# ScalarE copies the attention mask into PSUM for all 32 transposed score tiles of a batch, and TensorE adds it for none

## The chip, the cores and the metric

The kernel runs on one core of a Trainium2 chip. The time is the device time of one launch in microseconds (us), the median of several runs. Engines are named as the profile names them: PE is TensorE, with its weight loads shown apart as PEld; ACT is ScalarE, DVE is VectorE, POOL is GpSimd, and SP is the engine that issues most of the DMAs.

## The reference

A graph-attention layer with a residual and a layer norm, for 16 batches of 512 nodes, 256 features and 8 heads of 32:

```
scores = einsum('bhnd,bhmd->bhnm', x @ Wq, x @ Wk) / sqrt(32)
scores = where(adj, scores, -inf)
attn   = softmax(scores, axis=-1)
out    = relu(einsum('bhnm,bhmd->bhnd', attn, x @ Wv)) @ Wo
result = layernorm(x + out)
```

The mask `adj` (512 by 512 for each batch) is the same for all 8 heads. Everything is float32.

## The kernel before

Each batch has 32 score tiles of 128x512: 8 heads in two groups of 4 (g = 0 and 1), times 4 row blocks t. Tile number n runs over group, then row block, then head, so tiles 0 to 15 are group 0.

Every score tile is computed twice. Line 411 gives a tile of S (rows are queries), and DVE adds the mask to it and takes the row maximum (line 665). Line 428 gives a tile of S^T (rows are keys), to which the mask has to be added too; ACT then takes the exponential of it out of PSUM (line 570). The row maximum is subtracted inside the S^T matmul: it is one more row of the packed operand `q_pack`. So the maxima of a group must travel from DVE to PE (transposed on line 499), to ACT (line 603, `copy_max`) and by a DMA on SP (line 353, `q_pack<-q_pack`) before the group's first S^T tile can run. The packed operands themselves come the same way: PE projects (line 478), ACT rounds (`hi`, line 593), DVE takes the rest (`lo`, line 679), and SP lays them out in six DMAs for each group (line 346).

The S^T tiles take three PSUM banks in turn (`ps_st`). The transposed mask is added in one of two ways. For a *seeded* tile ACT copies the mask into the bank first (line 580, `seed`), and the matmul accumulates on it. For a tile that isn't seeded the matmul starts the bank anew, and a second matmul of the mask with a bf16 identity (line 432) adds the mask behind it. The table `SEEDED` names the tiles, modulo 8. A seeded S^T matmul waits for its seed; an unseeded one waits only until the exponential of three tiles before has emptied the bank.

The order is written out by hand. A period of the program has 32 positions. At position p PE issues the S^T tile p + 8 of the batch and the S tile p of the next batch, and then the jobs that the table `EXTRA` has for that position; from position 24 on, the S^T tiles are those of the next batch. ACT issues the exponential of tile p + 8, then the seed of tile p + 10 if there is one, then its own table's jobs (`SCALAR_EXTRA`). Each engine works strictly in its order. Periods 2 to 11 are a loop of five iterations with two periods each; the others are written out.

The lines that matter:

```
SEEDED = (0, 1, 2, 3, 4, 5)
AHEAD = 2
ST_BANKS = 3
def seeds_before(n):
    return sum(i % (2 * NT) in SEEDED for i in range(n))
```

and, of ACT's table, the jobs that follow the positions where the change adds a copy: (4, two mask_t copies), (12, hi_q), (14, hi_k), (20, v and a row of the norm), (28, a row and hi_q), (30, evac), (31, hi_k).

Of the kernel before, what the change touches and what calls it, by code (L numbers as in the profile page):

```python
# [28 lines left out]
SLOTS = 4  # L29


SEEDED = (0, 1, 2, 3, 4, 5)
AHEAD = 2
ST_BANKS = 3
WARM_UP = 20
# [122 lines left out]
def graph_attention(nc, x, adj, wq, wk, wv, wo, out):  # L158
    with ExitStack() as ctx:
# [112 lines left out]
        def seeds_before(n):  # L272

            return sum(i % (2 * NT) in SEEDED for i in range(n))

# [543 lines left out]
```

## Time and profile before

| what | value |
|---|---|
| median of 3 runs | 837.85 us (832.65 to 843.09) |
| the profiled execution | 836.02 us, span of its instructions 834.2 us |
| mean granted TensorE clock | 0.947 of full |
| PE busy | 744.1 us, 89% |
| PEld busy | 436.7 us, 52% |
| ACT busy | 632.0 us, 76% |
| DVE busy | 568.9 us, 68% |
| POOL busy | 534.1 us, 64% |
| chain that ended last, by engine | PE 59%, DMA 17%, ACT 8%, issue 7%, DVE 7% |

Busy shares are means over the whole span. The kernel has a start, some 14 periods of about 46 to 51 us that are alike, and an end without S tiles, so a share says little of where one engine holds up another; for that the rows of one period are read.

### The profile page before, as it was taken

Reading aid. Unit: us, or ns where it says so; the run is one execution under the profiler, and the core shown is the slowest. Engines: PE = TensorE matmul, PEld = TensorE weight load, DVE = VectorE, ACT = ScalarE, POOL = GpSimd, SP = SyncE. Lnnn points to the kernel's source line nnn. Section 1 sums busy time; section 2 is a strip of 40 time slices with the busy share of each in tenths; the row PEclk is TensorE's granted clock in tenths of the full one; section 3 lists DMA queues with packets and bytes.
Section 4 is the critical chain, followed back from the end, with each engine's and each line's share of the span. In section 5 each row is a group of like instructions: output and inputs, shape, how many; then the busy total and the mean of one; then the engine's idle time right before and its main releaser. Section 6 shows DMA issues by size and latency. Waiting matters only on the chain.

```text
span 834.2 us, 15044 instructions
## 1 busy us (share of the span) xinstructions
PE 744.1 (89%) x3963; PEld 436.7 (52%) x4024; DVE 568.9 (68%) x1477; ACT 632.0 (76%) x1220; POOL 534.1 (64%) x430
## 2 busy tenths in 40 slices
PE   6659999899998999989997999989899999999883
PEld 5335556465554655545554556555455655555422
DVE  3557678587866868576885868667685868787412
ACT  3128888788887888768887887868888878888860
POOL 3005658587683859668584867847595785859641
PEclk8669999999999999999999999989999999999976
DMA  7994939496874949578593958669394967842101
GB/s 185 123 134 83 145 86 138 96 146 95 142 113 117 136 103 145 81 132 122 128 137 93 145 84 159 88 137 131 110 137 69 173 78 153 114 94 33 52 24 52
DMA packets 63290, 94.15 MB, mean 113 GB/s; under 512 B 4769, under 2 KB 30369, under 8 KB 63233
## 3 DMA queue, kind: packets, MB, share of 16 engines
q1 hardware_dynamic: 62144, 92.49, 65.6%
q10 hardware_dynamic: 1088, 1.05, 0.4%
q14 instruction: 41, 0.33, 0.2%
q8 instruction: 17, 0.28, 0.2%
HBM read 34.60 MB, written 8.39 MB: 52 GB/s over the span
## 4 chain that ended last, share of the span: by engine, by line
PE 59%; DMA 17%; ACT 8%; issue 7%; DVE 7%; SPq 0%; POOL 0%; ACTq 0%; DVEq 0%; POOLq 0%
DMA q_pack<-q_pack 15%; PE ps_st L428 12%; PE ps_pv L444 12%; PE ps_s L411 11%; PE ps_short L478 8%; PE ps_short L519 7%; PE ps_short L457 4%; ACT probs_t L570 3%; DVE ps_s L665 3%; ACT ps_st L580 2%; PE ps_short L467 2%; DMA k_pack<-lo_k 1%; PE ps_st L432 1%; PE ps_short L499 1%; ACT q_pack L603 1%
## 5 line engine op out<-in xcount | busy, mean ns | idle before, releaser
L665 DVE CUSTOM_DVE_ANT_0 ps_s<-ps_s,mask 128x512 f32<-128x512 f32 x512 | 351.7, 700 | 186.0 <-PE ps_s L411 165.7
L570 ACT ACTIVATE probs_t<-ps_st 128x512 f32<-128x512 f32 x512 | 306.3, 607 | 127.3 <-PE ps_st L428 122.2
L774 POOL TENSOR_TENSOR probs_sum<-probs_sum,probs_t 128x512 f32<-128x512 f32 x248 | 315.7, 1304 | 5.8 <-ACT probs_t L570 1.2
L428 PE MATMUL ps_st<-q_pack,k_pack 97*128 97x512 f32 x512 | 232.9, 457 | 39.5 <-DMA q_pack<-q_pack 30.8
L411 PE MATMUL ps_s<-k_pack,q_pack 96*128 96x512 f32 x512 | 236.3, 463 | 11.3 <-DVE row_max L665 6.7
L580 ACT CAST ps_st<-mask_t 128x512 f32<-128x512 bf16 x384 | 231.5, 603 | 2.0
L774 POOL TENSOR_TENSOR probs_sum<-probs_t 128x512 f32<-128x512 f32 x124 | 154.6, 1278 | 65.7 <-ACT probs_t L570 65.7
L428 PEld LDWEIGHTS ps_st<-q_pack,k_pack 97*128 97x128 f32 x512 | 98.5, 193 | 140.1 <-issue 63.6
L785 POOL TENSOR_TENSOR attn_t<-attn_t,inv_t 128x512 f32<-128x512 f32 x32 | 40.9, 1278 | 186.5 <-DVE inv_t L706 177.8
L444 PE MATMUL ps_pv<-probs_t,v_sb 128*32 128x512 f32 x1024 | 137.3, 633 | 0.0
L411 PEld LDWEIGHTS ps_s<-k_pack,q_pack 96*128 96x128 f32 x512 | 101.9, 199 | 36.0 <-DVE row_max L665 20.8
L519 PE MATMUL ps_short<-w_o,attn_t 128*128 128x256 f32 x256 | 67.8, 401 | 9.3 <-DVE x_lo L673 5.7
L665 DVE DVE_READ_ACCUMULATOR2_ANT row_max<- 128x1 f32 x512 | 71.7, 140 | 0.0
L519 PEld LDWEIGHTS ps_short<-w_o,attn_t 128*128 128x128 f32 x256 | 50.3, 200 | 22.8 <-DVE x_lo L673 10.4
L444 PEld LDWEIGHTS ps_pv<-probs_t,v_sb 128*32 128x32 f32 x1024 | 24.5, 112 | 51.9 <-issue 41.1
L620 ACT ACTIVATE y<-y,shift,rstd 128x256 f32<-128x256 f32 x64 | 38.5, 607 | 16.3 <-DVE shift L730 16.3
L688 DVE TENSOR_SCALAR mask<-adj_in 128x512 bf16<-128x512 int32 x64 | 49.9, 782 | 0.7 <-DMA adj_in<-in_adj 0.7
L780 POOL TENSOR_TENSOR rstd<-var_eps,minus_half 128x4 f32<-128x4 f32 x16 | 16.3, 1020 | 35.4 <-DVE var_eps L726 35.3
L491 PE MATMUL ps_short<-w_hi_v,x_hi 128*128 128x256 f32 x128 | 36.2, 283 | 1.0 <-DVE x_lo L673 1.0
L491 PE MATMUL ps_short<-w_lo_v,x_hi 128*128 128x256 f32 x128 | 36.1, 282 | 0.0
L491 PE MATMUL ps_short<-w_hi_v,x_lo 128*128 128x256 f32 x128 | 36.1, 282 | 0.0
L609 ACT COPY mask_t<-ps_short 128x512 bf16<-128x512 bf16 x64 | 35.0, 615 | 0.0
(100 smaller groups left out, 808.5 us busy)
## 6 DMA issues: line engine op xcount, KB each, us to landing
adj_in<-in_adj SPq DMA_DIRECT2D x32, 512.0 KB, 7.2
q_pack<-hi_q SPq DMA_DIRECT2D x64, 256.0 KB, 6.1
k_pack<-hi_k SPq DMA_DIRECT2D x64, 256.0 KB, 8.7
q_pack<-lo_q SPq DMA_DIRECT2D x32, 256.0 KB, 5.8
k_pack<-lo_k SPq DMA_DIRECT2D x32, 256.0 KB, 11.0
y<-in_x SPq DMA_DIRECT2D x16, 512.0 KB, 3.7
out<-y SPq DMA_DIRECT2D x16, 512.0 KB, 3.0
x_in<-in_x SPq DMA_DIRECT2D x30, 256.0 KB, 3.6
```

Source lines behind the costliest of these rows:

```text
L411: pe.matmul(ps_s[n % 2][:, :], q_pack[b.parity][0:ROWS, g * HG + i, t * P:(t + 1) * P], k_pack[b.parity][0:ROWS, g * HG + i, :], start=Tru ...
L428: mm = pe.matmul(bank[:, :], k_pack[b.parity][0:ROWS + 1, g * HG + i, t * P:(t + 1) * P], q_pack[b.parity][0:ROWS + 1, g * HG + i, :], sta ...
L444: mm = pe.matmul(ps_pv[i * DK:(i + 1) * DK, :], v_sb[b.parity][:, t, h * DK:(h + 1) * DK], probs_t[:, slot_of(g, t), i, :], start=(t == 0) ...
L478: mm = pe.matmul(bank[:, :], w[n][:, k, cols], xt[b.parity][:, k, :], start=(k == 0 and i == 0), stop=(k == KT - 1 and i == 2))
L491: mm = pe.matmul(bank[:, i * D:(i + 1) * D], xt[b.parity][:, k, at], w["v"][:, k, :], start=(k == 0 and p == 0), stop=(k == KT - 1 and p = ...
L519: mm = pe.matmul(bank[:, i * D:(i + 1) * D], attn_t[g][:, t * P:(t + 1) * P], w_o[:, g, :], start=(g == 0), stop=(g == G - 1))
L570: act.activation(probs_t[:, slot_of(g, t), i, :], ps_st[n % ST_BANKS][:, :], ACT.Exp, scale=SCALE).then_inc(probs_ready, 1)
L580: act.copy(ps_st[n % ST_BANKS][:, :], mask_t[b.parity][:, place(n)[1], :]).then_inc(mask_seeded, 1)
L665: dve.tensor_tensor_reduce(ps_s[n % 2][:, :], ps_s[n % 2][:, :], mask[b.parity][:, t, :], 1.0, -3.0e38, ALU.add, ALU.max, row_max[b.parity ...
L688: dve.tensor_scalar(mask[b.parity][:, t, :], adj_in[:, t % 2, :], 0, MASKED, ALU.is_equal, ALU.mult).then_inc(mask_made, 1)
L774: ins = pool.tensor_tensor(probs_sum[g][:, i, :], so_far[:, i, :], probs_t[:, slot_of(g, t), i, :], ALU.add)
L785: pool.tensor_tensor(attn_t[g][:, :], attn_t[g][:, :], inv_t[:, :], ALU.mult).then_inc(attn_ready, 1)
```

## The change

The table `SEEDED` grows from six of each eight tiles to all eight, so that ACT copies the mask for 32 tiles of a batch and not 24. The branch of `scores_transposed` with the second matmul (line 432) is never taken.

```
-SEEDED = (0, 1, 2, 3, 4, 5)
+SEEDED = (0, 1, 2, 3, 4, 5, 6, 7)
```

DVE, POOL and SP keep every instruction and its place. Three places show what moves on ACT and PE.

ACT at position 4 of the period of batch 0. `ps_st` are the banks of S^T, `probs_t` the exponentials, `mask_t1` the next batch's mask. Before:

```order
L570 ACTIVATE probs_t<-ps_st0 128x512 [waits scores_t_ready]
L608 REGISTER_ALU [waits scores_t_ready]
L609 COPY mask_t1<-ps_short1 128x512 [waits mask_t_ready] x2
L569 REGISTER_ALU
L570 ACTIVATE probs_t<-ps_st1 128x512 [waits scores_t_ready]
L569 REGISTER_ALU
L570 ACTIVATE probs_t<-ps_st2 128x512 [waits scores_t_ready]
L580 CAST ps_st1<-mask_t0 128x512 [waits probs_ready]
```

With the change:

```order
L570 ACTIVATE probs_t<-ps_st0 128x512 [waits scores_t_ready]
L580 CAST ps_st2<-mask_t0 128x512 [waits probs_ready]
L608 REGISTER_ALU [waits scores_t_ready]
L609 COPY mask_t1<-ps_short1 128x512 [waits mask_t_ready] x2
L569 REGISTER_ALU
L570 ACTIVATE probs_t<-ps_st1 128x512 [waits scores_t_ready]
L580 CAST ps_st0<-mask_t0 128x512 [waits probs_ready]
L569 REGISTER_ALU
L570 ACTIVATE probs_t<-ps_st2 128x512 [waits scores_t_ready]
L580 CAST ps_st1<-mask_t0 128x512 [waits probs_ready]
```

The first exponential shown is that of tile 12. The seed of tile 14 comes in ahead of the two mask copies, and the seed of tile 15 behind them and behind the exponential of tile 13.

PE at positions 6 and 7 of the next period, where tiles 14 and 15 of S^T stand. Before:

```order
L428 MATMUL ps_st2<-q_pack1,k_pack1 128x512 [waits probs_ready]
L432 MATMUL ps_st2<-mask_t1,ident_bf 128x512
L411 MATMUL ps_s0<-k_pack0,q_pack0 128x512 [waits max_done]
L428 MATMUL ps_st0<-q_pack1,k_pack1 128x512 [waits probs_ready]
L432 MATMUL ps_st0<-mask_t1,ident_bf 128x512
L411 MATMUL ps_s1<-k_pack0,q_pack0 128x512 [waits max_done]
L519 MATMUL ps_short0<-w_o,attn_t0 128x256 [waits w_o_loaded,attn_ready]
```

With the change:

```order
L428 MATMUL ps_st2<-q_pack1,k_pack1 128x512 [waits mask_seeded]
L411 MATMUL ps_s0<-k_pack0,q_pack0 128x512 [waits max_done]
L428 MATMUL ps_st0<-q_pack1,k_pack1 128x512 [waits mask_seeded]
L411 MATMUL ps_s1<-k_pack0,q_pack0 128x512 [waits max_done]
L519 MATMUL ps_short0<-w_o,attn_t0 128x256 [waits w_o_loaded,attn_ready]
```

Two mask matmuls are gone, and both S^T matmuls now wait for ACT's seed and not for an exponential.

ACT at positions 28 to 30 of the period of batch 0, where the tiles are already those of batch 1 (`hi_q1` is the rounded projection, `attn_t1` the evacuated product of line 615). Before:

```order
L570 ACTIVATE probs_t<-ps_st1 128x512 [waits scores_t_ready]
L620 ACTIVATE y<-y,shift,rstd 128x256
L592 REGISTER_ALU [waits packs_laid11]
L593 CAST hi_q1<-ps_short0 128x512 [waits qk_ready]
L569 REGISTER_ALU
L570 ACTIVATE probs_t<-ps_st2 128x512 [waits scores_t_ready]
L569 REGISTER_ALU
L570 ACTIVATE probs_t<-ps_st0 128x512 [waits scores_t_ready]
L580 CAST ps_st2<-mask_t1 128x512 [waits probs_ready]
L613 REGISTER_ALU
L615 ACTIVATE attn_t1<-ps_pv 128x512 [waits out_ready,pv_ready]
```

With the change:

```order
L570 ACTIVATE probs_t<-ps_st1 128x512 [waits scores_t_ready]
L580 CAST ps_st0<-mask_t1 128x512 [waits probs_ready]
L620 ACTIVATE y<-y,shift,rstd 128x256
L592 REGISTER_ALU [waits packs_laid11]
L593 CAST hi_q1<-ps_short0 128x512 [waits qk_ready]
L569 REGISTER_ALU
L570 ACTIVATE probs_t<-ps_st2 128x512 [waits scores_t_ready]
L580 CAST ps_st1<-mask_t1 128x512 [waits probs_ready]
L569 REGISTER_ALU
L570 ACTIVATE probs_t<-ps_st0 128x512 [waits scores_t_ready]
L580 CAST ps_st2<-mask_t1 128x512 [waits probs_ready]
L613 REGISTER_ALU
```

The first row is the exponential of tile 4. Two seeds, of tiles 6 and 7, now stand ahead of the evacuation on line 615.

## Rows read from the trace of the kernel before

**Rows 1.** Page, part 1: busy time, share and instructions of each engine.

```profile
PE 744.1 (89%) x3963; PEld 436.7 (52%) x4024; DVE 568.9 (68%) x1477; ACT 632.0 (76%) x1220; POOL 534.1 (64%) x430
```

**Rows 2.** One period: stretch, length, busy of each engine, clock, DMA share, GB/s.

```profile
384.70:431.10 46.40, 43.93 (x248) 26.05 (x248) 35.59 (x93) 39.30 (x76) 34.17 (x28) 1.00 0.73 124
```

**Rows 3.** PE's waits from 96 to 768 us: total us, times, longest.

```profile
PE ps_st L428 <- DMA q_pack<-q_pack: 24.1, 14, 2.3
PE ps_short L467 <- DVE den_t L694: 11.6, 4, 3.9
```

**Rows 4.** The chain that ended last: start us, us, what.

```profile
413.44 0.23 PE ps_st L432
...
431.12 8.46 DMA q_pack<-q_pack
...
577.19 7.93 DMA q_pack<-q_pack
```

**Rows 5.** SP's timeline, first pack DMA of group 0 in two periods: start, us, engine.

```profile
424.91 0.56 SPq L346 DMA_DIRECT2D q_pack<-hi_q  x1
...
570.88 0.56 SPq L346 DMA_DIRECT2D q_pack<-hi_q  x1
```

**Rows 6.** Stretches of 1 us around these two issues, columns as in Rows 2.

```profile
425.00:426.00 1.00, 1.00 (x6) 0.44 (x5) 1.00 (x4) 1.00 (x3) 0.36 (x1) 1.00 0.44 162
...
571.00:572.00 1.00, 1.00 (x7) 0.46 (x5) 0.77 (x3) 1.00 (x4) 0.00 (x0) 1.00 0.00 0
```

**Rows 7.** Page, part 5: groups by line, columns busy us, mean ns, idle before.

```profile
L580 ACT CAST ps_st<-mask_t 128x512 f32<-128x512 bf16 x384 | 231.5, 603 | 2.0
...
L432 PE MATMUL ps_st<-mask_t,ident_bf 128*128 128x512 bf16 x67 | 27.2, 405 | 0.0
```

**Rows 8.** ACT's timeline, positions 4 to 6: start us, us, engine, line.

```profile
410.99 0.61 ACT L570 ACTIVATE probs_t<-ps_st 128x512 f32<-128x512 f32 x1
411.48 1.09 ACT L609 COPY mask_t<-ps_short 128x512 bf16<-128x512 bf16 x2
412.42 1.18 ACT L570 ACTIVATE probs_t<-ps_st 128x512 f32<-128x512 f32 x2
413.50 0.59 ACT L580 CAST ps_st<-mask_t 128x512 f32<-128x512 bf16 x1
```

**Rows 9.** PE's timeline, tile 15 of S^T at position 7.

```profile
413.04 0.40 PE L428 MATMUL ps_st<-q_pack,k_pack 97*128 97x512 f32 x1
```

**Rows 10.** ACT's timeline, positions 28 to 31.

```profile
398.95 0.61 ACT L570 ACTIVATE probs_t<-ps_st 128x512 f32<-128x512 f32 x1
...
400.50 1.31 ACT L570 ACTIVATE probs_t<-ps_st 128x512 f32<-128x512 f32 x2
...
402.21 0.60 ACT L615 ACTIVATE attn_t<-ps_pv 128x512 f32<-128x512 f32 x1
...
403.69 0.61 ACT L593 CAST hi_k<-ps_short 128x512 fp32r<-128x512 f32 x1
```

**Rows 11.** PE's timeline, position 0: tile 8 of S^T and the product with V.

```profile
402.62 0.40 PE L428 MATMUL ps_st<-q_pack,k_pack 97*128 97x512 f32 x1
...
403.34 1.07 PE L444 MATMUL ps_pv<-probs_t,v_sb 128*32 128x512 f32 x8
```

**Rows 12.** DVE's timeline: position 1 of an ordinary period, then a loop's back edge.

```profile
406.12 0.70 DVE L665 CUSTOM_DVE_ANT_0 ps_s<-ps_s,mask 128x512 f32<-128x512 f32 x1 [0.43 <-PE ps_s L411]
...
450.86 0.69 DVE L679 TENSOR_TENSOR lo_k<-ps_short,hi_k 128x512 fp32r<-128x512 f32 x1 [0.81 <-ACT hi_k L593]
454.30 0.70 DVE L665 CUSTOM_DVE_ANT_0 ps_s<-ps_s,mask 128x512 f32<-128x512 f32 x1 [2.75 <-PE ps_short L499]
```

**Rows 13.** ACT's hi_q at position 12, then DVE's lo_q at position 13.

```profile
423.25 0.61 ACT L593 CAST hi_q<-ps_short 128x512 fp32r<-128x512 f32 x1
...
424.12 0.69 DVE L679 TENSOR_TENSOR lo_q<-ps_short,hi_q 128x512 fp32r<-128x512 f32 x1
```

**Rows 14.** PE's waits from 768 us to the end, as in Rows 3.

```profile
PE ps_st L428 <- ACT ps_st L580: 5.8, 9, 1.3
```

## The prediction

> **What bounds the kernel now.** I read the busy shares first, and they are the trap here. PE is busy for 89% of the span and ACT for 76% [rows 1], so it looks as if work should go from PE to ACT. The stretches of single periods say the same: ACT is busy for 39.3 us of a period of 46.4 [rows 2]. These are means. What counts is which wait ends last at each place, so I went on to PE's waits and to the chain.
>
> PE's waits name one place first: the first S^T tile of a batch, at position 24, waits for the DMA that brings the row maxima, 14 times for 24.1 us, so 1.7 us in each period [rows 3]. That DMA is issued at 431.12 and lands 8.46 us later, at 439.58 [rows 4]. It is only a few KB; it is slow because it stands in the queue behind the six pack transfers of the same group, the first of which SP issues at 424.91, as soon as DVE has made `lo_q` [rows 5, 13]. So the clock that paces a period is: `lo_q` at position 13, then 439.58 - 424.91 = 14.67 us of transfers, then position 24, then PE's own chain from position 24 through the period's end to position 13 again. In another period the same distance is 577.19 + 7.93 - 570.88 = 14.24 us [rows 4, 5]. The difference of 0.43 us shows in the DMA share: at 571 us the engines stand idle, while at 425 us they are still at 0.44 with the end of the earlier pack [rows 6]. The landing follows `lo_q`, except for some 0.4 us in such periods.
>
> Hence a rule for costing: what PE gains or loses between positions 14 and 23 hides behind the transfers, up to the 1.7 us that PE waits there. What it gains or loses between position 24 and position 13 moves the end.
>
> **What the change removes.** 8 mask matmuls in each batch, 128 in all; the chain shows one at 0.23 us [rows 4]. (The group's row has 67 of them, since records are missing, and its mean of 405 ns overlaps the next matmul [rows 7].) 128 x 0.23 = 29 us of PE. Four of each eight stand at positions 14, 15, 22 and 23, under the transfers, and are worth nothing. The other four, at 6, 7, 30 and 31, are worth at most 4 x 0.23 x 16 = 15 us.
>
> **What it adds.** 128 copies on ACT. One lasts 603 ns [rows 7], but from start to start ACT's instructions are 0.47 to 0.49 us apart when nothing holds them (410.99 to 411.48; two mask copies in 0.94) [rows 8]. I take 0.49, so 8 x 0.49 = 3.9 us in each batch and 63 us in all.
>
> **What it makes wait.** A tile 6 or 7 modulo 8 needed only that its bank was empty, and could run three tiles ahead of ACT. Now its seed must be done, and the seed stands on ACT behind the exponential of two tiles before. Four places, by replaying the rows with the new copies in their order:
>
> *Positions 4 to 7, tiles 14 and 15.* The exponential of tile 12 starts at 410.99 [rows 8]. Then: seed 14 at 411.48, two mask copies from 411.97, exponential 13 at 412.91, seed 15 at 413.40, done 0.60 later at 414.00. PE ran tile 15 at 413.04 [rows 9]. It is 0.96 us late, of which 0.23 comes back from its own mask matmul. What stands behind it in PE's order (S, the output projection, pV, the projections of q and k) is PE work without a gap up to `lo_q`. Cost: 0.73 us.
>
> *Positions 28 to 0, tiles 6 and 7 of the next batch.* ACT goes from the exponential of tile 4 at 398.95 with hardly a gap [rows 10]. With two more copies the seed of tile 8 is the eighth instruction, at 398.95 + 7 x 0.49 = 402.38, done at 402.98; PE ran that tile at 402.62 [rows 11], so it is 0.36 late. Evacuation (402.21 before) starts at 402.87 and ends at 403.47, and the product with V (403.34 before) follows the S tile behind tile 8 at some 403.6. Cost: 0.3 us, the two mask matmuls already counted. Behind it, `hi_k` (403.69) comes 0.7 late and so does DVE's `lo_k`; there DVE's second maximum of the next period still waits 0.43 us for PE [rows 12], so I add nothing for it.
>
> *The same place at a loop's back edge*, four times in the run. DVE ends the loop's body with `lo_k`, already 0.81 us late for ACT, and starts the next period 2.75 us after its end [rows 12]; PE's transposes wait for what follows, 11.6 us in 4 times [rows 3]. Here the delay of `hi_k`, two copies or 1.0 us, passes whole. Cost: 1.0 in place of 0.3.
>
> *Positions 12 and 13, tile 22.* Its seed comes ahead of `hi_q`, which moves from 423.25 to 423.74 and ends at 424.35; `lo_q` started at 424.12 [rows 13]. Cost: 0.23 us, and straight into the transfers. The seeds of tiles 23, 30 and 31 hold PE by up to 1 us, but inside the 1.7 us of wait: nothing.
>
> **The sum.** An ordinary period: 0.73 + 0.3 + 0.23 = 1.3 us. Fifteen of them: 19.5. Back edges: 4 x 0.7 = 2.8. Off: some seven periods absorb 0.4 us of DMA backlog, 2.8. The end, without S tiles, is already paced by ACT (PE waits nine times for a seed, 5.8 us [rows 14]); three pairs of tiles there at 2 x 0.49 less one mask matmul of 0.23 are 2.3. Together 22 us. The profiled execution took 836.02 us, so 858; it lies 1.8 us under the median of the three runs, well inside their spread of 10. I predict **858 us**, 2.4% above the median.
>
> What no row shows is how much of a late seed passes on, since no seed of such a tile exists yet. From below it is bounded by nothing passing and all four mask matmuls coming back: 836 - 15 = 821. From above all copies pass: 836 + 63 = 899. The replay lies nearest to the rows themselves, so I keep it.
>
> **The rivals.**
> *Forecast, slower by some 22 us (0.59).* For it: ACT is without a gap at all four places. Spread 846 to 872.
>
> *The lateness is absorbed (0.24).* PE's wait for the maxima is 1.7 us per period, the delay 1.3. If the landing hangs on the DMA engines (a share of 0.73 over the period [rows 2]) more than on `lo_q`, the delay goes into that wait, and only the end's 2.3 us and a few tenths per period are left: 834 to 846. Against it: the share of 0.00 at 571 us, and a distance from `lo_q` that varies by only 0.4 us.
>
> *Faster (0.09).* ACT's gaps elsewhere let it run ahead, so that the seeds of tiles 6, 7, 14 and 15 are done when PE comes. It decides when PE has no wait for a seed at position 7. Then PE's 4 x 0.23 us per batch come back: 821. If the landing came earlier as well, all 29 us: 807. Against it: ACT can't run ahead, as an exponential waits for its own S^T tile, and the seed stands behind it.
> The Trainium skill (Perfetto Trace Analysis, section Identifying the Most-Contended Engine) calls the engine with the highest occupancy the one to optimise first and takes occupancy as a fair measure for ScalarE; by that ACT, at 39.3 + 3.9 = 43.2 of 46.4 us, has room, and the sum would be the 821 of this rival and not 858. The rows of single places disagree with the mean, and I follow the rows.
>
> *ACT paces everything (0.07).* Fewer gaps let every copy pass on, up to 63 us: 875 to 899. Against it: ACT waits for PE for 7 us of each period even now, and catches up there.
>
> *The change does not do what it says (0.01):* the order shows each copy and no mask matmul.
>
> **Range and chances.** Below 834 lies the faster rival, above 874 the last; together with the edges of the others that is about 2 in 10, so 834 to 874. A measurement of this kernel can tell about 2% from no change, which is 17 us. The forecast is beyond that in some seven of ten of its cases, 0.59 x 0.75 = 0.44, and with the last rival 0.52 for slower. Within 2%: the rest of the forecast and the absorbed case, 0.39. Faster: 0.09.
>
> **What would show it.** Right: at position 7 PE waits nearly 1 us for a seed; the distance from the landing to `lo_q` grows by about 1 us, that from `lo_q` to the landing stays at 14.2 to 14.7; the back edges grow by 1 us; ACT is busy for some 43 us of each period. Wrong: PE's wait at position 24 shrinks to near zero while periods stay at 46 to 49 us (absorbed), or no wait for seeds at 6 and 7 (faster), or ACT without gaps throughout (last rival).

## The result, and the profile after

The changed kernel takes **873.43 us** (median of 4 runs, 872.04 to 878.98), the kernel before 837.44 us beside it. The ratio is 1.044, with a 95% interval of 1.0373 to 1.0508: **slower by some 36 us**, where 22 were forecast. The direction was right, the size was not. The ratios here and below are estimated from runs in the faster of two states alone (left out are, among others, one run of 986 us with copies in batches 1 to 13 and one of 1729 us of the kernel before), so they need not be those of the two medians.

The profiled execution of the changed kernel took 878.98 us, with a span of 877.2; it is the slowest of the four, so against [rows 1 to 14] it shows 43 us and not 36. The page, part 1 and the two groups of part 5 that the change touches:

```profile
PE 750.1 (86%) x3896; PEld 433.1 (49%) x3896; DVE 580.3 (66%) x1477; ACT 692.8 (79%) x1348; POOL 533.7 (61%) x430
...
L580 ACT CAST ps_st<-mask_t 128x512 f32<-128x512 bf16 x512 | 315.7, 617 | 2.0
L428 PE MATMUL ps_st<-q_pack,k_pack 97*128 97x512 f32 x512 | 249.8, 489 | 72.5 <-ACT ps_st L580 54.7
```

ACT is busy for 61 us more than in [rows 1], and for only 79% of the span. PE stood idle for 72.5 us ahead of its S^T matmuls, 54.7 of them for a seed. PE's waits from 96 to 768 us (total, times, longest), as in [rows 3]:

```profile
PE ps_st L428 <- ACT ps_st L580: 37.4, 66, 1.2
PE ps_short L467 <- DVE den_t L694: 19.4, 4, 5.0
PE ps_st L428 <- DMA q_pack<-q_pack: 9.3, 12, 1.9
```

Three things moved. The seeds are now PE's longest wait. The wait for the row maxima fell from 24.1 us in 14 waits to 9.3 in 12, as PE now comes late to it. And the four waits for DVE at the loop's back edges rose from 11.6 to 19.4 us.

The chain that ended last, by engine:

```profile
ACT 36%; PE 29%; issue 14%; DMA 14%; DVE 4%; ACTq 1%; SPq 1%; DVEq 0%; POOL 0%; POOLq 0%
```

PE was 59% of it before and ACT 8%. The row maxima's DMA is issued twice in each period (at positions 1 and 17), so its issues on SP cut the two executions into the same pieces; a piece is called a half below. Summed by the stages of the forecast:

| stretch of the profiled execution | before, us | after, us | difference | forecast |
|---|---|---|---|---|
| start, to position 17 of the period of batch 1 | 142.29 | 150.71 | +8.4 | +2.6 |
| 12 periods: four halves with a back edge | 110.0 | 119.9 | +9.9 | +4.0 |
| 12 periods: the other 20 halves | 466.9 | 482.8 | +15.9 | +11.6 |
| the rest, to the end | 115.0 | 123.8 | +8.8 | +3.6 |
| sum | 834.2 | 877.2 | +43.0 | +21.8 |

(The forecast's column is its own sum spread out: 1.3 us for each ordinary period, 1.0 for a back edge, less 2.8 for the absorbed backlog, and 2.3 for the end.) No row of the table came out below its forecast. The experiments ask why.

### The profile page after: what moved, and what is told of

Same layout as the page of the kernel before. It is cut to its first block, busy times and chain, and to the rows that moved or that the text cites. A ratio compares the mean times of both kernels' runs of the same rounds, so it can differ in the third digit from the quotient of the medians.

```text
span 877.2 us, 14790 instructions
## 1 busy us (share of the span) xinstructions
PE 750.1 (86%) x3896; PEld 433.1 (49%) x3896; DVE 580.3 (66%) x1477; ACT 692.8 (79%) x1348; POOL 533.7 (61%) x430
## 4 chain that ended last, share of the span: by engine, by line
ACT 36%; PE 29%; issue 14%; DMA 14%; DVE 4%; ACTq 1%; SPq 1%; DVEq 0%; POOL 0%; POOLq 0%
ACT probs_t L570 14%; DMA q_pack<-q_pack 12%; ACT ps_st L580 10%; PE ps_pv L444 9%; PE ps_st L428 7%; PE ps_short L519 5%; PE ps_s L411 3%; ACT mask_t L609 3%; DVE ps_s L665 2%; PE ps_short L467 2%; ACT hi_k L593 2%; ACT hi_q L593 2%; ACT attn_t L615 2%; DMA k_pack<-lo_k 1%; ACT y L620 1%
## 5 line engine op out<-in xcount | busy, mean ns | idle before, releaser
L570 ACT ACTIVATE probs_t<-ps_st 128x512 f32<-128x512 f32 x512 | 315.3, 616 | 114.3 <-PE ps_st L428 111.9
L580 ACT CAST ps_st<-mask_t 128x512 f32<-128x512 bf16 x512 | 315.7, 617 | 2.0
L428 PE MATMUL ps_st<-q_pack,k_pack 97*128 97x512 f32 x512 | 249.8, 489 | 72.5 <-ACT ps_st L580 54.7
L411 PE MATMUL ps_s<-k_pack,q_pack 96*128 96x512 f32 x512 | 216.0, 424 | 8.2 <-DVE row_max L665 4.3
L688 DVE TENSOR_SCALAR mask<-adj_in 128x512 bf16<-128x512 int32 x64 | 57.4, 900 | 0.0
L467 PE MATMUL ps_short<-ident,x_in 128*128 128x128 f32 x120 | 21.1, 303 | 20.3 <-DVE den_t L694 19.4
```

The source lines that it names most:

```text
L411: pe.matmul(ps_s[n % 2][:, :], q_pack[b.parity][0:ROWS, g * HG + i, t * P:(t + 1) * P], k_pack[b.parity][0:ROWS, g * HG + i, :], start=Tru ...
L428: mm = pe.matmul(bank[:, :], k_pack[b.parity][0:ROWS + 1, g * HG + i, t * P:(t + 1) * P], q_pack[b.parity][0:ROWS + 1, g * HG + i, :], sta ...
L570: act.activation(probs_t[:, slot_of(g, t), i, :], ps_st[n % ST_BANKS][:, :], ACT.Exp, scale=SCALE).then_inc(probs_ready, 1)
L580: act.copy(ps_st[n % ST_BANKS][:, :], mask_t[b.parity][:, place(n)[1], :]).then_inc(mask_seeded, 1)
L688: dve.tensor_scalar(mask[b.parity][:, t, :], adj_in[:, t % 2, :], 0, MASKED, ALU.is_equal, ALU.mult).then_inc(mask_made, 1)
```

## The experiments

The medians of the kernels, and the ratio to the kernel before that ran beside them:

| kernel | median, us | ratio (95% interval) |
|---|---|---|
| copies added for tiles 6, 7 only | 857.47 | 1.0287 (1.0226 to 1.0348) |
| for tiles 14, 15 only | 854.79 | 1.0215 (1.0188 to 1.0242) |
| for tiles 22, 23 only | 848.94 | 1.015 (1.0121 to 1.0178) |
| for tiles 30, 31 only | 835.64 | 0.9977 (0.9944 to 1.001) |
| the change, two mask copies two positions later | 868.59 | 1.0369 (1.0302 to 1.0437) |
| the change, two loads later at back edges | 866.22 | 1.0316 (1.0232 to 1.04) |
| before, loop written out | 819.44 | 0.9794 (0.9728 to 0.9859) |
| the change, loop written out | 853.04 | 1.0179 (1.0111 to 1.0247) |
| written out, copies added in batches 0, 14, 15 | 838.64 | 1.0011 (0.998 to 1.0042) |
| written out, copies added in batches 1 to 13 | 838.89 | 1.0003 (0.9962 to 1.0044) |
| written out, tiles 30, 31 in all batches | 818.19 | 0.9746 (0.9671 to 0.9821) |
| written out, tiles 30, 31 in batches 0 to 12 | 814.36 | 0.9768 (0.97 to 0.9835) |

### Which of the four places costs

Each kernel adds the copies of one pair of tiles in each batch; of the first:

```
-SEEDED = (0, 1, 2, 3, 4, 5)
+SEEDED = tuple(n for n in range(TILES) if n - n // 8 * 8 < 6 or n in (6, 7))
-            return sum(i % (2 * NT) in SEEDED for i in range(n))
+            return sum(i % TILES in SEEDED for i in range(n))
```

Tiles 6 and 7:

> Only tiles 6 and 7 of the 32 are seeded besides those of before (one pair of the four). Theory of the places (what a late seed costs depends on what stands behind it): this pair delays the seed of tile 8, the evacuation and hi_k at the period's end, 0.3 us in each ordinary period, and at the four back edges of the loop, where DVE starts the next period only after lo_k, about 2 to 3 us each with the slower clock that follows a long gap of PE: in all 12 to 17 us over before. The gap of DVE at the back edges should be about 4.8 us here, as with the whole change, against 2.7 in three of four before. Rival, ACT's total (each copy passes on the same share wherever it stands): a quarter of the change's 36 us, 9 us.

Tiles 14 and 15:

> Only tiles 14 and 15 are seeded besides those of before. Theory of the places: the seed of tile 15 stands behind two mask copies and comes about 1.1 us late, and all PE work up to lo_q moves with it; 0.9 us in each of 15 periods, 13 to 15 us over before, the back edges as before. Rival, ACT's total: 9 us.

Tiles 22 and 23:

> Only tiles 22 and 23 are seeded besides those of before. Theory of the places: tile 22's copy pushes hi_q and so lo_q by 0.2 to 0.3 us, straight into the transfers; the rest hides under them: 3 to 5 us over before. Rival, ACT's total: 9 us.

Tiles 30 and 31:

> Only tiles 30 and 31 are seeded besides those of before. Theory of the places: PE waits up to 1 us for both seeds, but under the wait for the maxima, which only shrinks from 1.7 us: 0 to 2 us over before, what there is of it from the run's end. Rival, ACT's total: 9 us.

The medians lie 20, 18 and 12 us above the 837.21 beside them for the first three pairs, and 2 below for the last, whose interval holds no change. The rival, 9 us for each pair, falls. Tiles 30 and 31 came as expected, tiles 6 and 7 and tiles 14 and 15 some 3 us above their ranges, and tiles 22 and 23 cost more than twice theirs. They sum to 48 us, above the whole change (and to 42 with the lowest of the first kernel's four runs, 851.24 to 866.33 us): the places are not independent.

The pieces between SP's issues tell where. With tiles 6 and 7 alone an ordinary half that holds their place took 24.63 us for 24.34, so 0.29, the forecast's 0.3; but the four halves with a back edge took 30.91, 29.90, 30.39 and 31.59 for 27.78, 28.31, 26.80 and 27.10: 12.8 us in all, with gaps of DVE of 4.41 to 4.92 us there. With tiles 14 and 15 alone an ordinary half cost 0.94 where 0.73 was forecast. With tiles 22 and 23 alone `lo_q` came 0.30 late where 0.23 was forecast, and a period without disturbance was 46.65 us for 46.43. So these places were sized about right, and their excess is elsewhere: at the back edges, at the start and the end, and in halves where PE's clock fell: with tiles 22 and 23 alone it fell behind position 24 in 9 of the 12 middle periods (those of batches 2 to 13), and in 4 in the kernel before.

### The back edges

At a back edge of the changed kernel, DVE's timeline, then SP's (start us, us, engine, line, idle before in brackets):

```profile
473.30 0.69 DVE L679 TENSOR_TENSOR lo_k<-ps_short,hi_k 128x512 fp32r<-128x512 f32 x1 [1.31 <-ACT hi_k L593]
478.82 0.70 DVE L665 CUSTOM_DVE_ANT_0 ps_s<-ps_s,mask 128x512 f32<-128x512 f32 x1 [4.83 <-issue]
```

```profile
472.36 0.39 SPq L367 DMA_DIRECT2D y<-in_x  x1
473.07 0.38 SPq L363 DMA_DIRECT2D adj_in<-in_adj  x1
```

DVE ends the loop's body with `lo_k` and then stands for 4.83 us with nothing to wait for that the profile shows; in the row of the kernel before the gap was 2.75 [rows 12]. `lo_k` waits 1.31 us for `hi_k` and not 0.81, and so ends after SP has issued two loads of 512 KB each. In the kernel before, `lo_k` ends ahead of the second load's issue at three edges (at 451.55 for 451.70, by 0.15 to 0.27 us), with gaps of 2.63 to 2.75 us; at the fourth, the first in time, it ends 0.43 us behind it, and the gap is 4.19. While DVE stands, one packet of an instruction queue moves (part 3 of the view of DMAs, 474 to 479 us):

```profile
q14 instruction: 1, 0.01, 0.4%
```

My reading was that DVE's next instructions after the jump come by a transfer, and that this transfer stands behind the two loads. The test holds the loads at the back edge until DVE is through its first maximum:

```
                 wait_apart(sp, out_stored, b.count(16, 0), sp_passed)
+                if b.j is not None and b.off == 1:
+                    wait_apart(sp, max_done, b.plus(2).count(TILES, 1), sp_passed)
                 sp.dma_start(y[:, :, :], x_v[b.index]).then_inc(residual_loaded, 16)
```

> The changed kernel with its loop, and the loads of y and adj_in (512 KB each) at the loop's back edge held until DVE has done the first maximum behind it. Theory A: after the jump DVE's next instructions come by a transfer that stands behind these two loads; its gap falls from 4.8 to about 2.7 us, each of the four back edges shortens by 2 us or a little more, and the time is 863 to 867. Rival B: the gap is the jump's own, whatever the DMA engines carry: 4.8 us stays and the time is 872 to 876. Rival C: the loads come too late for the mask of position 6, and the time rises.

Measured: 866.22 us, 7.2 below the changed kernel's 873.43, as theory A had it. DVE's and SP's timelines at the same edge:

```profile
467.70 0.69 DVE L681 TENSOR_TENSOR lo_k<-ps_short,hi_k 128x512 fp32r<-128x512 f32 x1 [1.30 <-ACT hi_k L595]
471.01 0.70 DVE L667 CUSTOM_DVE_ANT_0 ps_s<-ps_s,mask 128x512 f32<-128x512 f32 x1 [2.61 <-PE ps_short L501]
```

```profile
472.02 0.38 SPq L369 DMA_DIRECT2D y<-in_x  x1
472.74 0.38 SPq L363 DMA_DIRECT2D adj_in<-in_adj  x1
```

`hi_k` is as late as before (1.30), but the gap is 2.61 us, and at the other three edges 2.62 to 2.66. So the loads in front make the gap 2 us longer; that is shown. What they hold up can be read from the instruction packet (8 KB) of the view above. Narrowed to 0.1 us, the view puts it between 476.5 and 476.6 us, 2.6 us behind the end of `lo_k`; in the kernel before it came at 451.9, and with the loads held at 468.7, both 0.4 us behind. At all twelve edges of these three kernels DVE starts 2.2 to 2.4 us after this packet begins: the gap is longer because the packet comes later. (For the shorter gaps the profile names PE's transposes, line 499 or 501, as what ended them; these end 0.36 to 2.85 us ahead of DVE's start at the twelve edges, so it isn't they that set it.) That fits the Trainium skill (Runtime: NRT & Kernel Launch, section Instruction fetch mechanics), by which a taken branch to a page that isn't held forces a fetch before the engine can go on. That the packet is DVE's is inferred from this constant distance; the queue's name doesn't say it. In the looped kernels of the single pairs the gap goes the same way: 2.64 to 2.87 us where `lo_k` ends ahead of the second load's issue, 3.35 to 4.92 where it ends behind it, and 2.98 where the two coincide.

The longer gap can have a second price. Stretches behind the same edge of the changed kernel (length, busy of PE, PEld, DVE, ACT, POOL with counts, granted clock, DMA share, GB/s):

```profile
476.00:479.00 3.00, 0.07 (x1) 0.00 (x0) 0.18 (x1) 0.58 (x1) 0.00 (x0) 1.00 0.23 87
...
483.00:487.00 4.00, 4.00 (x17) 3.02 (x16) 2.87 (x7) 3.89 (x9) 4.00 (x5) 0.50 0.69 152
```

PE does nothing for 3 us, and from 483 to 487 it works at a granted 0.50, so at the lower of its two levels, 1.2 GHz. In the kernel before, the stretch behind the edge after `lo_k` at 450.86 ran at 1.00:

```profile
458.00:462.00 4.00, 3.49 (x20) 2.25 (x18) 2.99 (x8) 4.00 (x9) 4.00 (x4) 1.00 0.70 152
```

This edge is the best case of the kernel before. Over the 12 us behind DVE's restart the granted clock was 0.72 at all four edges of the changed kernel, 0.86, 1.00, 1.00 and 0.72 in the kernel before, and 0.86, 0.86, 0.86 and 1.00 with the loads held. So the clock falls behind short gaps too, but less often or for less long.

### Without the loop

All periods were written out, in the kernel before and in the changed one:

```
-    for b in range(FIRST, LOOP_FROM):
+    for b in range(FIRST, LOOP_TO):
         period(Batch(b))
-    with eng.Fori(LOOP_FROM // 2, LOOP_TO // 2) as j:
-        for off in range(2):
-            period(Batch(off, j, LOOP_FROM // 2))
```

The kernel before:

> The kernel before with the loop of five iterations written out, all else the same. Theory of the back edges: the four gaps of DVE (2.7 to 4.2 us) go, so some 4 x 2.5 = 10 us come off, 828, if the written-out code starts without gaps of its own. Rival: the gap is there in straight code too (fetching instructions costs the same), then no change, 837.

The changed kernel:

> The changed kernel with the loop written out. Theory of the back edges: the four gaps of 4.8 us and the slow clock behind them go; what is left of the change's 36 us over the written-out kernel before is the ordinary periods, 15 x 1.5 = 22, and start and end: 25 to 30 us over before_flat. Rival, that the change costs the same wherever the loop is: 36 us over before_flat.

The loop costs 18 us in the kernel before (837.87 to 819.44), more than either theory had: so the jump itself is paid for, and not only the loads ahead of it. Written out, `lo_k` and the next maximum stand without a gap on DVE. The change on top of it costs 33.6 us, above the 25 to 30 I expected: the back edges are a part of the cost in the looped kernel, but by the medians the change is hardly cheaper without them. (By the profiled executions it costs 34.0 us written out and 43.0 looped, the latter in the slowest of its four runs.) Half-periods of the written-out pair (SP's issue to SP's issue): from position 1 to 17, 22.22 to 23.63 us, so +1.41; from 17 to 1, 23.65 to 24.48 in halves that nothing disturbs. The 12 middle periods together took 561.8 and 579.4 us, +17.6, or 1.47 each; the start +3.8; and from there to the end 112.9 and 125.4, +12.5, where 3.6 was forecast. Of the 17.6 us, 16.8 lie in the halves from position 1 to 17 and only 0.8 in the others, as the clock fell in five of these without the copies (halves of 25.35 to 25.92 us) and in one with them.

One thing stays open here: in the middle of the loop's body, where there is no jump, a half from position 17 to 1 takes 24.34 us in the kernel before and 23.6 or 24.16 written out. No run looked for its cause.

### Where the copies fall

The copies were then split by batch in the written-out kernel, which needs a count of the seeds by batch:

```
+def full(b):
+    return b in (0, 14, 15)
...
+        def is_seeded(b, n):
+            return full(b.off) or n % (2 * NT) in SEEDED
+
+        def seeds_before(b, n):
+            return sum(is_seeded(Batch(c), i) for c in range(b.off) for i in range(TILES)) + sum(
+                is_seeded(b, i) for i in range(n))
```

The other kernel has `return 0 < b < 14` in its place.

> Kernel before with its loop written out, and the eight extra copies only in batches 0, 14 and 15 (24 of the 128). Theory A: in the halves of a period in which no pack transfer stands ahead of the row maxima (positions 1 to 17 of the first period, the last two periods) PE has no wait of 1.7 us under which a late seed can hide, and every pair of tiles costs: about 3 us for each of these three halves, 3 to 4 us for the last half and the end, together 12 to 15 us over the 819.4 of the written-out kernel, so 831 to 835. Rival B: each batch costs the same, 33.6 / 16 = 2.1 us, so 3 x 2.1 = 6 us, 825 to 827.

> The complement: the loop written out, the extra copies only in batches 1 to 13 (104 of the 128). Theory A: ordinary periods cost some 1.5 us each, so 18 to 21 us over 819.4: 837 to 841. Rival B: 13 x 2.1 = 27 us: 846 to 848.

24 copies at the ends cost 19.2 us (838.64 against 819.44), and 104 in the middle 19.5 us (838.89). Rival B, the same for each batch, falls. Theory A had the middle right and the ends too small by 4. By pieces: the half of positions 1 to 17 of the first period took 23.77 us for 20.62, the two halves that follow position 1 of batch 14's period 23.49 for 20.51 and 23.87 for 20.50, and the remainder 52.44 for 48.85. That is 13.1 us, as theory A had it; 4.4 more were spent in the 12 middle periods, which hold no added copy and where the clock fell in 7 halves for 5 (below). The runs agree that part of the 19.2 us is clock: their median granted clock is 0.94 with the copies at the ends, 0.955 without any and 0.961 with those in the middle.

PE's waits from position 1 of batch 14's period to position 1 of batch 15's show why (735.2 to 782.56 us with the copies at the ends, then the same two halves, 726.94 to 767.95, of the written-out kernel before):

```profile
PE ps_st L433 <- ACT ps_st L585: 6.6, 14, 1.1
```

```profile
PE ps_st L425 <- ACT ps_st L577: 2.4, 7, 0.5
```

In these halves there are no pack transfers in front of the row maxima, as no further batch is projected, and no wait of 1.7 us for them: the view has no row of it. So nothing hides the seeds of tiles 22, 23, 30 and 31, which the forecast took for all but free in the periods. The clock adds to it: the first of the two halves ran at 1.00 (first row) and now at 0.93 (second).

```profile
726.94:747.45 20.51, 19.20 (x109) 10.10 (x108) 16.54 (x46) 17.41 (x34) 19.57 (x16) 1.00 0.62 78
```

```profile
735.20:758.69 23.49, 20.10 (x105) 10.20 (x104) 16.72 (x47) 19.56 (x38) 21.20 (x18) 0.93 0.54 68
```

### The mask copies ahead of tile 15's seed

The forecast's largest term rests on two mask copies that stand ahead of the seed of tile 15. Here they go to position 6, behind that seed:

```
-(4, "mask_t", 0, 1), (4, "mask_t", 1, 1), (9, "x_t", 1, 2),
+(6, "mask_t", 0, 1), (6, "mask_t", 1, 1), (9, "x_t", 1, 2),
```

> The changed kernel with ACT's first two mask_t copies moved from position 4 to position 6, behind the seed of tile 15. Theory of the places: that seed is then done 0.95 us earlier and PE hardly waits for it, so the 0.9 us of that place come back in each period: 12 to 14 us under the changed kernel, 860. A cost could come at position 8, where PE's output projection waits for the bank that these copies empty: up to 0.5 us a period back. Rival, ACT's total: the number of ACT's instructions is the same, so the time is: 873.

Measured: 868.59 us, so 4.8 came back, less than half of what I expected. An ordinary half of positions 1 to 17 fell from 23.51 to 23.01 us, so half of what this place costs, and PE's longest wait for a seed from 1.2 to 0.9 us. By the order, part of the lateness only moved: the exponential of tile 15 and the seed of tile 17 stand behind the mask copies now. PE's waits ahead of the output projection stayed at 4.5 us, so the cost that was expected there did not come. The mask copies sharpen the price of this place; they don't make it.

### A seed that splits PE's wait

Tiles 30 and 31 alone cost nothing in the first experiment. Written out, the same:

```
-SEEDED = (0, 1, 2, 3, 4, 5)
+SEEDED = tuple(n for n in range(TILES) if n - n // 8 * 8 < 6 or n in (30, 31))
```

> The loop written out, and copies added for tiles 30 and 31 only. Theory A: these two seeds hold PE inside its wait at position 24 and shorten its idle time there, so the clock falls less often behind it (four ordinary halves of 25.4 us in the written-out kernel become 23.7): 3 to 6 us gained, 1 to 2 lost at the end: 814 to 819. Rival B: no effect on the clock, 819 to 822.

The time is 818.19 us, 1.3 under the kernel without them; but inside, two things of 7 us cancel: SP issues the row maxima at position 17 of batch 13's period at 696.40 for 703.92 us, and this is lost again by the end. The gain is at position 24. PE's timeline there, without the added seeds and with them:

```profile
570.91 0.57 PE L425 MATMUL ps_st<-q_pack,k_pack 97*128 97x512 f32 x1 [1.58 <-DMA q_pack<-q_pack]
```

```profile
562.27 0.50 PE L425 MATMUL ps_st<-q_pack,k_pack 97*128 97x512 f32 x1 [0.58 <-ACT ps_st L577]
564.25 0.50 PE L425 MATMUL ps_st<-q_pack,k_pack 97*128 97x512 f32 x1 [0.53 <-ACT ps_st L577]
566.10 0.50 PE L425 MATMUL ps_st<-q_pack,k_pack 97*128 97x512 f32 x1 [0.40 <-DMA q_pack<-q_pack]
```

And the 3 us behind each (columns as above):

```profile
571.00:574.00 3.00, 3.00 (x14) 0.80 (x18) 0.76 (x2) 1.60 (x3) 2.86 (x3) 0.53 0.01 3
```

```profile
566.00:569.00 3.00, 2.90 (x20) 1.04 (x21) 0.76 (x2) 2.58 (x5) 2.86 (x4) 1.00 0.05 14
```

PE waits for about the same 1.5 us in both, once in one piece and once in three. Behind the one piece its clock was granted at 0.53, behind the three at 1.00. The whole half that holds this place, without and with the added seeds:

```profile
562.65:588.00 25.35, 23.72 (x126) 13.51 (x124) 15.80 (x40) 19.89 (x39) 13.29 (x12) 0.93 0.53 107
```

```profile
557.88:582.02 24.14, 22.30 (x126) 13.19 (x122) 16.27 (x40) 21.02 (x41) 13.51 (x12) 1.00 0.55 113
```

In the written-out kernel five halves of the 12 middle periods went the first way (25.35 to 25.92 us at 0.93), here none. It isn't every time: in the other periods of the same kernel the clock held at 1.00 after such a wait. But the six written-out kernels agree. In their 12 middle periods, one profiled execution of each, the clock fell in 12 of 24 such halves without added seeds for tiles 30 and 31 (the kernel before; copies at the ends) and in 4 of 48 with them.

The last run leaves these seeds out where they only cost:

```
+def full(b, n):
+    return n in (30, 31) and b < 13
```

> The loop written out, and the copies for tiles 30 and 31 in batches 0 to 12 only. Theory A: with the copies in all batches the written-out kernel reached position 17 of the 14th period 7.5 us sooner (696.4 against 703.9 us), since the granted clock did not fall behind PE's idle time at position 24, and lost 7.4 us from there to its end, where nothing hides the copies; without those of the last three batches it keeps the gain: 819.4 - 7 = 812 (810 to 815). Rival B: the 7.5 us were a chance of that execution: 817 to 820.

The median is 814.36 us (809.8 to 820.04), the lowest of all kernels here and inside theory A's range, though two halves still ran at 0.93 (25.92 and 25.80 us) and position 17 of batch 13's period was reached at 700.46. The ratio, 0.9768 (0.97 to 0.9835), can't be told from that of the written-out kernel alone, 0.9794 (0.9728 to 0.9859). That both beat the kernel before is shown, and that the clock falls less often behind a split wait; that the added copies make the kernel faster is not.

## Why the prediction was right in direction and too small

The 873.43 us lie at the upper edge of the range, 834 to 874, between the forecast's own spread (846 to 872) and the rival in which ACT paces everything (875 to 899).

**The mechanism held.** A late seed is not absorbed where it lies outside the transfers. At position 7 PE waits for the seed of tile 15, and `lo_q` and the landing of the row maxima follow (PE's, ACT's, DVE's and SP's timelines and the chain, of the period that answers to [rows 2]):

```profile
434.44 0.50 PE L428 MATMUL ps_st<-q_pack,k_pack 97*128 97x512 f32 x1 [1.17 <-ACT ps_st L580]
...
444.96 0.61 ACT L593 CAST hi_q<-ps_short 128x512 fp32r<-128x512 f32 x1
...
445.61 0.69 DVE L679 TENSOR_TENSOR lo_q<-ps_short,hi_q 128x512 fp32r<-128x512 f32 x1
...
446.41 0.56 SPq L346 DMA_DIRECT2D q_pack<-hi_q  x1
...
452.86 8.20 DMA q_pack<-q_pack
```

From SP's issue at position 1 (429.35, and 409.03 before) to `lo_q` it is 16.26 us, 15.09 before: 1.17 for the 0.96 of positions 4 to 7 and 12 to 13. From `lo_q` to the landing (461.06) it is 15.45 us, 15.46 before [rows 5, 13, 4]. The period is 48.11 us long and ACT is busy for 42.91 of it, near the 43.2 that were named:

```profile
404.75:452.86 48.11, 43.74 (x241) 25.53 (x242) 36.45 (x92) 42.91 (x84) 34.19 (x28) 1.00 0.72 120
```

The absorbed rival is out, as the wait at position 24 shrank while periods grew by 1.7 us. The faster rival is out: PE waits for a seed at position 7. So is the one where ACT paces everything, outside the ends: ACT still waits some 5 us of a period. The 821 of the faster rival was tied to the Trainium skill (Perfetto Trace Analysis, section Identifying the Most-Contended Engine), and there the prediction read too little of it: for TensorE the section rejects matmul busy time as a measure of how near its peak it is, and goes by the work done against the peak and by the busy share of the weight loads. The weight loads were busy for 52% before and 49% after, below ACT's 76 and 79%, so by them this rule does not call for work to be moved from PE to ACT, and the time that rose by 4.4% is not against it.

**"Inside the 1.7 us of wait: nothing"** failed at the ends. It is right where pack transfers stand ahead of the maxima (tiles 30 and 31 alone: 0.9977). It was carried over to the periods of batches 0 and 14, and for batch 15, where [rows 14] already showed ACT as the pacer, 2.3 us were too little. The split by batch puts 13.1 us, the clock's part included, on these pieces, against the 4 to 5 in the sum (2.3 for the end, and the ordinary price of the three halves). This is the largest miss in the written-out kernel, and start and end together are 11 of the 21 us by which the looped profile exceeds the forecast.

**"The delay of `hi_k`, two copies or 1.0 us, passes whole"** was too small a price for a back edge: the halves grew by 2.03, 1.81, 3.24 and 2.80 us. The step took DVE's gap of 2.75 us in [rows 12] for a constant. It depends on what the DMA engines have in front. At the edge of [rows 12] `lo_k` itself came only 0.70 us later after SP's issue at position 17 (20.44 for 19.74), and that made the gap 4.83 us, and 4.70 to 4.93 at all four; the lower clock came on top. The experiment with the later loads gave back 7.2 us.

**"Some seven periods absorb 0.4 us of DMA backlog"** failed. In the changed kernel the DMA engines are idle when the first pack of that period is issued:

```profile
446.00:447.00 1.00, 0.93 (x5) 0.41 (x3) 1.00 (x4) 1.00 (x4) 0.00 (x0) 1.00 0.01 2
```

The landing still comes 14.65 us after the issue, as the 14.67 of the kernel before with a share of 0.44 [rows 6]. In periods of the other parity it is 14.2 to 14.4 us in both kernels. The 0.43 us was a difference between two sorts of periods and no backlog, and the 2.8 us that were taken off should have stayed.

**The four small places** were sized nearly right: 0.94 for 0.73 (tiles 14 and 15), 0.29 for 0.3 (tiles 6 and 7), 0.30 for 0.23 (tile 22). Together an undisturbed period grew by 1.7 us for the 1.3 forecast. One reason for the shortfall is the start-to-start distance of a seed to the next instruction on ACT: 0.51 us in this period, for the 0.49 in the replay.

**What the sum lacked altogether** is PE's clock as something that the change moves. At the start, behind position 24 of batch 0's period, one half took 27.48 us in the looped changed kernel and 24.15 in the written-out one, behind waits of 1.86 and 1.83 us. Two us of each:

```profile
110.00:112.00 2.00, 2.00 (x12) 0.40 (x8) 0.60 (x2) 0.94 (x2) 2.00 (x3) 0.50 0.07 23
```

```profile
108.00:110.00 2.00, 2.00 (x16) 0.92 (x9) 0.25 (x2) 1.16 (x3) 2.00 (x3) 1.00 0.09 27
```

In the first the clock fell, in the second it did not. The clock's part of the 36 us can't be given exactly, but the granted clocks of the runs bound it. An estimate: with a mean of 0.947 over 834 us, PE is at its lower level for 88 us in the kernel before; with 0.942 to 0.945 over some 871 us, for 96 to 101 us in the runs of the changed one other than the profiled one. In these 8 to 13 us more PE's clock is half as fast, so the clock accounts for at most some 6 of the 36 us. In the profiled execution (0.935) it is 114 us, and so at most 13 of the 43.

## What to carry to other kernels

A slack that hides a cost in the steady state has to be looked for again at the start, at the end and at each back edge: 24 copies at the ends cost as much here as 104 in the middle, though only 13.1 of their 19.2 us were spent at the ends themselves. A gap that the profile calls "issue", behind a jump, isn't a constant; here it got longer when large loads were issued ahead of it, and writing the loop out or holding the loads is worth trying first (18 us and 7 us here). And when two places read differently, as 14.24 and 14.67 us did, look whether it goes by parity (every other period) before explaining it by load.

## What the runs showed of the hardware that was not expected

- The gap of DVE behind a loop's jump was 2.6 to 3.0 us with at most one load of 512 KB issued before the body's last DVE instruction had ended, and 3.35 to 5.04 us with two (all looped kernels here); written out, there is none. An 8 KB instruction packet began 2.2 to 2.4 us before DVE's restart at each edge of the three kernels that were compared, and it came late where the gap was long.
- A wait of PE of 1.58 us in one piece was followed by 3 us at a granted clock of 0.53, the same wait in three pieces of 0.58, 0.53 and 0.40 us by 1.00. Waits of 1.86 and 1.83 us at the same place of two kernels went one way each. In the middle periods of the written-out kernels the clock fell in 12 of 24 halves without the split and in 4 of 48 with it.
- Taking a mask matmul from PE and giving ACT a copy is worth nothing where PE has slack, even where ACT is idle for a fifth of the span: a copy that PE waits for is paid at ACT's 0.49 to 0.51 us, and 0.23 us comes back.
